# Gated delta-rule attention on eight cores: heads and token groups taken in rounds, the inverse grown on ScalarE, first and last stage rearranged

**Trace summary.** The page is one execution under the profiler, slowest core; times in us unless marked ns, Lnnn a source line. Parts: engine busy times, 40 slices in busy tenths (PEclk is TensorE's granted clock), DMA queues, the critical chain, the costliest instruction groups (busy, mean ns, idle before and its releaser), DMA issues. The chain is left out here.

```text
span 3090.0 us, 168584 instructions; the slowest of 8 cores (3057.7 to 3090.0 us)
## 1 busy us (share of the span) xinstructions
PE 2915.5 (94%) x75464; PEld 2009.5 (65%) x75464; DVE 2441.5 (79%) x6025; ACT 2068.3 (67%) x4827; POOL 1794.0 (58%) x2906
## 2 busy tenths in 40 slices
PE   6799999999999999999999999999999999999977
PEld 4466666677666666666666676666666666666633
DVE  3688888888888777887787787789999999999711
ACT  3577776677777666676676676677677777777521
POOL 1366666666666555665666665566666666666500
PEclk9799999999999889999999999999999999999878
DMA  6000000000000000000010010000100110000000
GB/s 145 26 21 21 21 20 19 19 22 22 21 21 21 16 19 19 20 26 26 23 28 26 25 28 24 28 25 28 29 27 27 29 29 27 26 28 23 10 0 7
DMA packets 140912, 79.11 MB, mean 26 GB/s; under 512 B 27536, under 2 KB 138640, under 8 KB 140192
## 3 DMA queue, kind: packets, MB, share of 16 engines
q1 hardware_dynamic: 139632, 66.16, 7.8%
q0 software_dynamic: 560, 2.16, 0.2%
HBM read 67.76 MB, written 0.52 MB: 22 GB/s over the span
## 5 line engine op out<-in xcount | busy, mean ns | idle before, releaser
L1201 POOL TENSOR_TENSOR KB<-KB,tot 128x256 f32<-128x256 f32 x768 | 535.0, 697 | 937.7 <-PE bank L677 472.0
L624 PE MATMUL bank<-hn,w_qkv 128*128 128x512 f32 (+1 forms) x1280 | 649.7, 589 | 15.2 <-DMA w_qkv<-in_L_attn_wv_dram 12.1
L1284 DVE SCALAR_TENSOR_TENSOR acc<-bank,HP,acc 128x511 f32<-128x511 f32 (+2 forms) x864 | 636.3, 736 | 3.2 <-ACT hnew L925 3.0
L1335 DVE TENSOR_TENSOR QKF<-QKF,tot 128x256 f32<-128x256 f32 (+1 forms) x768 | 527.5, 687 | 6.1
L677 PEld LDWEIGHTS bank<-QKF,KB 128*32 128x32 f32 x16384 | 182.5, 113 | 273.1 <-DVE QKF L1335 196.9
L918 ACT ACT_TABLE_LOAD x261 | 334.9, 1283 | 12.4 <-PEq L56 8.5
L1016 ACT ACTIVATE U<-bank,nD 128x128 f32<-128x128 f32 x512 | 188.3, 368 | 172.1 <-PE bank L733 171.9
L698 PEld LDWEIGHTS bank<-inv,Am 32*32 32x32 f32 x16384 | 184.5, 108 | 176.8 <-DVE inv L1343 99.9
L1194 POOL TENSOR_TENSOR tot<-tot 128x128 f32<-128x128 f32 (+4 forms) x640 | 283.7, 443 | 10.0
L677 PE MATMUL bank<-QKF,KB 128*32 128x16 f32 (+1 forms) x16384 | 235.9, 190 | 22.9 <-issue 5.6
L698 PE MATMUL bank<-inv,Am 32*32 32x16 f32 x16384 | 238.3, 182 | 17.7 <-issue 8.7
(11 more groups left out here) (226 smaller groups left out, 6432.8 us busy)
## 6 DMA issues: line engine op xcount, KB each, us to landing
w_qkv<-in_L_attn_wv_dram SPq DMA_DIRECT2D x128, 128.0 KB, 2.2
w_qkv<-in_L_attn_wk_dram SPq DMA_DIRECT2D x128, 128.0 KB, 2.2
w_fb<-in_L_attn_f_b_dram SPq DMA_DIRECT2D x128, 64.0 KB, 1.9
w_qkv<-in_L_attn_wq_dram SPq DMA_DIRECT2D x64, 128.0 KB, 2.3
w_o<-in_L_attn_wo_dram SPq DMA_DIRECT2D x32, 128.0 KB, 2.0
w_s<-in_L_attn_w_dram SPq DMA_DIRECT2D x3, 1024.0 KB, 11.9
xs<-in_L_attn_x_dram POOLq DMA_DIRECT2D x1, 2048.0 KB, 16.1
w_gb<-in_L_attn_g_b_dram SPq DMA_DIRECT2D x32, 64.0 KB, 1.8
```

Of the source, the lines that this page charges most:

```text
L624: mm = eng.matmul(bk("p" + "qkv"[n_], t)[:, first:], w_qkv[t % 2][:, n_, k, :], hn[:, k, tok], start=(k == 0), stop=(k == KD - 1))
L1201: eng.tensor_tensor(e_, e_, t_.to_broadcast([P, GROUP // (2 * m), m]), ALU.mult).then_inc(ev[f"gk{s}"], 1)
L1284: tell(eng.scalar_tensor_tensor(dst, bk("p" + x_, t)[:, 0:GROUP - sh], w_, dst, ALU.mult, ALU.add), f"{x_}t{j}")
L1335: tell(eng.tensor_tensor(o_, o_, t_.unsqueeze(1).to_broadcast([P, nf, GROUP // (2 * m), m]), ALU.mult), f"gq{s}")
```

**Starting point.**

| | us |
|---|---|
| median of 3 runs (lowest, highest) | 3092.55 (3074.57, 3097.96) |
| the profiled execution | 3091.74 |
| its span, slowest core (fastest core) | 3090.0 (3057.7) |
| busy, PE / DVE / ACT / POOL | 2915.5 / 2441.5 / 2068.3 / 1794.0 |
| mean granted TensorE clock of the slowest core | 0.955 |

**Task.**

```python
# x 2 x 2048 x 256; 32 heads of 128; everything fp32
h = layernorm(x) * (1 + ca) + sa
x = x + ga * attn(h);  h = layernorm(x) * (1 + cb) + sb
x = x + gb * ffn(h)                  # ffn: W2 @ fwht(silu(W1 h) * (W3 h)), 1024 wide

def attn(x):
    h = rmsnorm(x)
    q, k, v = (silu(causal_conv4(h @ w)) for w in (wq, wk, wv))
    g = -exp(A_log) * softplus(h @ f_a @ f_b + dt_bias);  beta = sigmoid(h @ b_w)
    q, k = l2norm(q) * 128 ** -0.5, l2norm(k)
    for t in tokens:                 # state St: 128 x 128 for each head
        St = St * exp(g[t])[:, None]
        St = St + beta[t] * outer(k[t], v[t] - k[t] @ St)
        o[t] = q[t] @ St
    o = rmsnorm(o * sigmoid(h @ g_a @ g_b)) * onorm_w
    x = x + o @ wo
    return x + (silu(rmsnorm(x) @ w1) * (rmsnorm(x) @ w3)) @ w2
```

**Patch.**

- The order of tiles. Round r holds four positions: head r of group 0, head r - 1 of group 1, head r - 2 of group 2 (history) and head r - 3 of group 3 (own). There are 35 rounds, so 140 positions for 128 tiles; 12 positions, six in the first three rounds and six in the last three, are empty and their work is left out (`on`).
- All four engines have a new order of instructions in a step, some parts moved to a neighbouring step, and the PSUM banks are given out anew.
- ScalarE copies the second product of each doubling into the inverse, whose target block is zero there, where VectorE added it. ScalarE no longer copies z + dt_bias out of PSUM; VectorE reads it there twice (clip and maximum).
- First stage: the turning and mixing of W2 is spread over the groups instead of following them; w1, w2, w3 are loaded during the middle stage, and the first tiles' k, v and f_b weights in the first stage; x of the own tokens is transposed in the first stage.
- Last stage: all is done in two halves of 256 tokens, interleaved, with the output stored by halves.

```diff
     HALF = P // 2
-    OWN = S - GROUP
+    HG = GROUP // 2
     QUART = P // 4
-    TILES = NG * HTOT
-    FULL0 = (NG - 1) * HTOT
-    QHALO0 = FULL0 - HTOT
-    assert (D, f_a.shape[1]) == (2 * P, P) and C * P == GROUP and S % GROUP == 0 and NG > 1
-
+    TILES = 4 * (HTOT + 3)
+    ORDER = [(r_ - q_, q_ - 4 + NG) for r_ in range(HTOT + 3) for q_ in range(4)]
+    assert (D, f_a.shape[1]) == (2 * P, P) and C * P == GROUP and S % GROUP == 0 and 1 < NG <= 4
+
+    def on(t):
...
+            had, w_mm, w_cp, across = (sem(n_) for n_ in ("had", "w_mm", "w_cp", "across"))
+            WORK = [("down", 0), ("down", 1), ("mix", 0), ("down", 2), ("mix", 1), ("down", 3), ("mix", 2), ("turn", 0),
+                    ("mix", 3)] + [("turn", n) for n in range(1, 8)] + [("x", k) for k in range(KD)]
+            PART = [range(0), range(0, 7), range(7, 12), range(12, 18)] if NG == 4 else [range(0, 7), range(7, 18)]
+            WBANK = (4, 6, 7)
+            DOWN_DONE = [WORK.index(("down", i)) + 1 for i in range(4)]
...
+                        eng.dma_start(W2n, W2.rearrange("(k p) n -> p k n", p=P)).then_inc(ld_W[0], 16)
                         for s_, d_ in ((W1n, W1), (W3n, W3)):
-                            eng.dma_start(s_[:, :, :], d_.rearrange("(f p) n -> p f n", p=P)).then_inc(ld_W, 16)
-                        eng.dma_start(W2n[:, :, :], W2.rearrange("(k p) n -> p k n", p=P)).then_inc(ld_W, 16)
+                            eng.dma_start(s_, d_.rearrange("(f p) n -> p f n", p=P)).then_inc(ld_W[1], 16)
                         for n_ in range(3):
                             eng.dma_start(HP[:, :, n_ * KS:(n_ + 1) * KS], conv_d[n_]).then_inc(hp_in, 16)
                         eng.dma_start(HP[:, :, 3 * KS:HPN], dt_d.unsqueeze(2)).then_inc(hp_in, 16)
-                        for s_, d_ in ((w1_s, w1), (w3_s, w3)):
-                            eng.dma_start(s_[:, :, :], d_.rearrange("(k p) n -> p k n", p=P)).then_inc(ld_f, 16)
-                        eng.dma_start(w2_s[:, :, :], w2.rearrange("(f p) n -> p f n", p=P)).then_inc(ld_f, 16)
                         eng.dma_start(n2[:, :], norm2_w.rearrange("(k p) -> p k", p=P)).then_inc(ld_f, 16)
-                        eng.dma_start(xt[:, :, :], x[OWN:, :].rearrange("(s p) d -> p s d", p=P)).then_inc(ld_f, 16)
+                        for i in range(2):
+                            cols = slice(ORDER[EARLY[i]][0] * P, (ORDER[EARLY[i]][0] + 1) * P)
+                            for n_ in (1, 2):
+                                eng.dma_start(w_qkv[i][:, n_, :, :], wqkv_d[n_][:, :, cols]).then_inc(w_in[n_][i], 16)
...
                     for g in range(NG):
                         sums(g)
                         if g < NG - 1:
                             turn_x(g + 1)
-                        for n in range(8 * g // NG, 8 * (g + 1) // NG):
-                            turn_weights(n)
+                        for j in PART[g]:
+                            weights(j)
                         low_rank(g)
-                    eng.wait_ge(h_done, NG)
-                    for i in range(4):
-                        turn_down_weights(i)
-                        if i:
-                            mix_down_weights(i - 1)
-                    mix_down_weights(3)
...
-                  (0, 0), "pz": (0, 0)}
+            BK = {"G": 4, "K0": 3, "K1": 4, "K2": 5, "K3": 5, "L0": 0, "L1": 4, "L2": 0, "L3": 5, "L4": 4, "L5": 3, "L6": 4,
+                  "O": 3, "S0": 3, "S1": 0, "S2": 5, "S3": 2, "W0": 3, "W1": 0, "W2": 5, "W3": 0, "Y1": 4,
+                  "Y2": 3, "Y3": 0, "Y4": 0, "Y5": 1, "Y6": 3, "Z1": 1, "Z2": 0, "Z3": 0, "Z4": 0, "Z5": 0,
+                  "Z6": 3, "ZS": 0, "pd": 3, "pk": 5, "pkt": 4, "pq": 3, "pqs": 4, "pss": 4, "pv": 1, "pvt":
+                  1, "pz": 2}

             def bk(name, t):
-                return bank[BK[name][t % 2]]
+                if name == "pq" and not full(t):
+                    name = "pqs"
+                return bank[BK[name]]
...
             def full(t):
-                return FULL0 <= t < TILES
+                return on(t) and group(t) == NG - 1

             def has_q(t):
-                return QHALO0 <= t < TILES
+                return on(t) and group(t) >= NG - 2
+
+            def tiles_to(t, test, step=1):
+                return sum(test(x_) for x_ in range(t, -1, -step))

             def nth(name, t):
                 per, left = SERIES.get(name, (1, 0))
-                return per * (t - FIRST.get(name, 0) + 1) - left
...
             def head(t):
-                return t % HTOT
+                return ORDER[t][0]

             def group(t):
-                return t // HTOT
+                return ORDER[t][1]

...
+                    def load_ffn(j):
+                        n_, f = j % 3, j // 3
+                        if n_ < 2:
+                            dst, src = (w1_s, w3_s)[n_], (w1, w3)[n_].rearrange("(k p) n -> p k n", p=P)
+                            eng.dma_start(dst[:, :, f * P:(f + 1) * P], src[:, :, f * P:(f + 1) * P]).then_inc(ld_f, 16)
+                        else:
+                            eng.dma_start(w2_s[:, f, :], w2[f * P:(f + 1) * P, :]).then_inc(ld_f, 16)
+
                     for i in range(-6, TILES):
+                        if 3 <= i < 3 + FT:
+                            for j in range(3):
+                                load_ffn(3 * (i - 3) + j)
+                        if on(i + 5): load_w(1, i + 5)
                         if full(i + 3): load_gb(i + 3)
+                        if on(i + 6): load_w(2, i + 6)
+                        if on(i + 6): load_fb(i + 6)
                         if has_q(i + 6): load_w(0, i + 6)
-                        if on(i + 6): load_fb(i + 6)
-                        if on(i + 6): load_w(2, i + 6)
                         if full(i + 2): load_wo(i + 2)
-                        if on(i + 6): load_w(1, i + 6)

                 @block.tensor
                 def _(eng):
                     def project(n_, k, t):
...
                     def step(i):
+                        if on(i + 3): project(1, 1, i + 3)
+                        if on(i + 2):
+                            after(eng, "kodd", i + 2)
+                            after(eng, "ktc", i + 1)
+                            after(eng, "kb0", i + 2)
+                            after(eng, "gq0", i + 2)
+                            level(1, i + 2)
+                        if on(i + 1):
+                            after(eng, "y5pc", i + 1)
+                            after(eng, "rc0", i + 1)
+                            z_product(6, i + 1)
+                        if on(i + 2):
+                            after(eng, "vtc", i + 2)
+                            after(eng, "tr0", i + 2)
+                            z_product(1, i + 2)
...
-                    def take_z(t):
-                        eng.activation(zp[:, :], bk("pz", t)[:, :], ACT.Identity,
-                                       bias=HP[:, head(t), 3 * KS:HPN]).then_inc(ev["zp"], 1)
...
+                    def take_inverse(s, t):
+                        eng.activation(blocks(flat(invT), s)[:, :, 1, :], packed(bk(f"Y{s}", t), s), ACT.Copy).then_inc(ev[f"ic{s}"], 1)
...
                     def clip_z(t):
-                        eng.tensor_scalar(zc[:, :], zp[:, :], SOFTPLUS_MAX, None, ALU.min).then_inc(ev["zc"], 1)
+                        eng.tensor_scalar(zc[:, :], bk("pz", t)[:, :], HP[:, head(t), 3 * KS:HPN], SOFTPLUS_MAX,
+                                          ALU.add, ALU.min).then_inc(ev["zc"], 1)

                     def softplus_low(t):
                         eng.scalar_tensor_tensor(u[:, :], r[:, :], -1.0, u[:, :], ALU.add, ALU.subtract).then_inc(ev["ulow"], 1)

                     def softplus_max(t):
-                        eng.tensor_tensor(r[:, :], r[:, :], zp[:, :], ALU.max).then_inc(ev["smax"], 1)
+                        eng.scalar_tensor_tensor(r[:, :], bk("pz", t)[:, :], HP[:, head(t), 3 * KS:HPN], r[:, :],
+                                                 ALU.add, ALU.max).then_inc(ev["smax"], 1)
...
-                    def grow_inverse(s, t):
-                        o_ = blocks(flat(invT), s)[:, :, 1, :]
-                        eng.tensor_tensor(o_, o_, packed(bk(f"Y{s}", t), s), ALU.add).then_inc(ev[f"up{s}"], 1)
...
+                        if on(i + 3):
+                            after(eng, "rnd", i + 3)
+                            softplus_low(i + 3)
+                        if on(i + 2):
+                            after(eng, "lvl1", i + 2)
+                            take_level(1, i + 2)
+                        if on(i + 2):
+                            after(eng, "tinit", i + 2)
+                            turn_inverse(0, i + 2)
+                        if full(i + 2): take_query_level(1, i + 2)
+                        if on(i + 2): grow_queries(1, i + 2)
+                        if on(i + 3):
+                            after(eng, "acck", i + 3)
```

(238 more changed lines are left out.)

858 lines of the change are left out of this document (374 added, 484 removed), and 5 rows, old and new, of the table BK.

**Effect.** Slower: a run takes 11.3% more time than it did.

The changed kernel takes 3427.39 us (median; 3421.28 to 3437.86) against 3084.68 us for the kernel before on the same chip: 1.113 times as long, interval 1.110 to 1.117. Every core is slower, 3389.3 to 3419.4 us where before it was 3057.7 to 3090.0. In single runs one die had a lower clock and was slower; the ratios and their intervals leave such runs out.

What follows compares the result with a forecast made beforehand. The prediction took TensorE to bound the middle stage, unevenly between history and own tiles. Its terms, -155 us for mixing, +110 for empty positions and -40 for first and last stages, summed to -85 us: 3008 us, range 2910 to 3110.

Steps and rivals of the forecast that it cites:

- The gain of mixing: Middle stage: own tiles' extra products fill some 3 us of history-tile slack; round 89.9 to 85 us, -155 us over 32 rounds.
- The clock: Middle stage, mixed rounds: the granted clock should stay nearer to full; no size of its own, within the 85 us round.
- The empty positions: Thin start and end of the middle stage: twelve added positions at some 9 us each, about +110 us.
- First stage: First stage: 13.0 us wait for first weights goes, W2's turning and mixing no longer follows the last group; together -28 us.
- Last stage: Last stage: halves cover waits for norms and for the last product of each network, -12 us.
- ScalarE in the inverse: Middle stage: VectorE loses the additions to the inverse and its load evens out; no size of its own.
- The way to the slower side: Middle stage: thin steps cost full 20 us each, 240 us; full rounds gain only 3%; near 3145 us; slower by over 1% 0.16.

**Why the prediction was wrong.**

The forecast was 3008 us, 85 us faster; the kernel is 343 us slower, 1.113 times as long. Laid over one another by ratios to the kernel before, the runs give the causes in order:

| step | ratio | us |
|---|---|---|
| history and own tiles mixed, old order of instructions, no empty positions | 1.039 | +121 |
| the six empty positions at the end | 1.072 | +100 |
| new order of instructions, banks, ScalarE's share, first and last stage | 1.090 | +57 |
| the six empty positions at the start | 1.113 | +71 |

The main cause is that the twelve empty positions leave the pipeline thin at both ends: +171 us, half of the loss, by pairs of runs that differed in these positions (the pair for the end also in waits added there). The runs are from different chips, and each ratio has an interval of 7 to 14 us to either side.

The other half lies in the full rounds, and the order of the table hides what makes it up: 94.0 us a round against 88.4 before, about 160 us over 29 rounds. At full clock the difference is only about 1 us (86.6 against 85.6). The rest, some 130 us by this estimate, goes with the clock, 0.92 in the changed kernel's rounds.

**The gain of mixing, forecast at 5 us a round or 155 us.** This is the step that failed. It compared a history tile of 21.2 us with an own tile of 26.3 us, took the small difference against 8 us more products as 3 us of hidden slack in history tiles, and let the extra products fill it. But the two weren't at the same clock. The 21.2 us are 33 tiles from this stretch of the kernel before:

```profile
1000.00:1700.00 700.00, 667.04 (x18809) 475.03 (x18810) 550.05 (x1417) 478.18 (x1134) 424.47 (x726) 0.93 0.08 23
```

There the clock was 0.93, among own tiles 0.99. (The 26.3 us, 19 starts counted in 500 us, are 26.9 us from start to start.) At full clock a history tile took 19.57 us with PE busy 18.94, an own tile 26.91 with PE busy 26.55: 7.3 us apart for 7.6 us more work. The 8 us were well judged; there was 0.6 us to fill, not 3. With the order of tiles alone changed, a round at full clock took 88.3 us against 85.6 us before, PE busy unchanged (83.6 and 83.4). TensorE, which waited 2.2 us a round, then waited 4.7 us. Most of the added wait is for VectorE: ahead of the products of a doubling level TensorE waited 2.4 us a round for VectorE's scaling of the keys and queries or its growing of the inverse, 67.5 us in 28 rounds, where the whole middle stage before had 13.2 us. A reading of this, not shown by a run: each engine runs its list of instructions in order, and a step with parts of an own tile in it is long on one engine at a place where the others have a short one. With the changed kernel's order of instructions the few mixed rounds that had full clock, in a run of it without the empty positions at the start, took 86.6 us: most of the loss was taken back, and still nothing gained. That this order adds 57 us to the whole all the same fits its lower clock. The whole kernel with the order of tiles alone changed was 121 us slower, more than 32 x 2.7 = 86 us; its rounds were compared with tiles of a trace from another chip, and the remaining 35 us aren't accounted for.

**The clock, forecast to stay nearer to full.** It went the other way, 0.955 to 0.882. Mixing alone leaves it at 0.97 in full rounds. The new order of instructions, with its banks, takes it to 0.92: run on history tiles alone, without mixing, it has 21.3 us a tile at 0.92 against 20.5 at 0.96 before, while at full clock it is no slower (19.44 against 19.57). ScalarE's new share isn't the cause: with the inverse grown on VectorE again the clock from 700 to 1500 us was 0.91. In the window from 700 to 1500 us TensorE is idle 46 us after and 33 us before, in waits of which the profile shows none over 2.6 us. The Trainium skill, "TensorE: Matmul & The Clock Gate", Part 1, "What's actually happening", says that the throttled state is the default and that activity releases it. The rows agree in kind: 0.62 where tiles are few. The Trainium skill, same page, section "A second HAM failure mode: psum-queue depth-cycling", tells of a bf16 kernel in which short idle times between groups of matmuls made the clock swing between its two levels. The rows agree in kind: 0.92 in full rounds with short waits only. That the added waits are what lowers the clock wasn't isolated by a run.

**The empty positions, forecast at 9 us each, 110 us.** The direction was right and the size short: this term of the sum was too small by 61 us. The trace before has 20.2 us for a step with one or two tiles in it; the forecast took less than half of it, and about 14 us were right. Ending with them cost 100 us and beginning with them 71 us, 14 us for a position. An own tile followed by three empty positions took 68.3 us against 26.9 in a full pipeline, at a clock of 0.62 and with TensorE busy 382 of 613 us: the rest is waiting.

**First stage, forecast at -28 us.** It gave 5 us. The wait of 13.0 us for the first weights is gone, but the weight turning and mixing, and the transposes of the own tokens' x, now sit between the groups' own work on TensorE and ScalarE. TensorE's timeline, the last group's product for beta and the first projection, before and then after:

```profile
76.13 1.87 PE L248 MATMUL bank<-bw_s,hn 128*128 128x32 f32 x16
96.60 2.07 PE L624 MATMUL bank<-hn,w_qkv 128*128 128x512 f32 x2 [12.13 <-DMA w_qkv<-in_L_attn_wv_dram]
```

```profile
84.84 1.87 PE L282 MATMUL bank<-bw_s,hn 128*128 128x32 f32 x16
90.94 3.75 PE L647 MATMUL bank<-hn,w_qkv 128*128 128x512 f32 x4 [4.23 <-PEq L59]
```

The groups end 8.7 us later, the middle stage begins 5.7 us earlier. The mixing of the weights was not a tail to be cut off; it was work to be done somewhere, and ahead of the last group it delays that group.

**Last stage, forecast at -12 us.** Right. From the start of the last output product to the end it is 3419.4 - 3304.0 = 115.4 us after, which holds both its halves, and 3090.0 - 2961.4 = 128.6 us before: 13 us less.

**ScalarE in the inverse.** The forecast counted it as relief for VectorE without a size of its own. With this work put back on VectorE, the kernel took 1.128 times the time before instead of 1.113, so the move is worth about 45 us.

The way to the slower side that the prediction named, thin steps at their full 20 us and a gain of only 3% in full rounds, pointed the right way; it too took for granted that full rounds gain. Its 3145 us don't follow from its own terms: 240 us less 3% of 32 x 89.9 us (86 us) and less 40 us at the two ends is 3207 us. The 240 us were too much, 171 us were measured.

**What to carry to other kernels.**

Before reading slack out of two stages that differ in time per tile, put them at the same granted clock: take the tiles of each stage that had it full, and compare length and busy time there. In a pipeline interleaved by hand an empty position isn't free: 14 us each here, where a tile took 20 to 27. Leave such positions out where dependencies allow and let the next tile move up: with none at the end, in the old order of instructions, the last six tiles took 146 us, with six of them 266. An order of instructions that is as quick at full clock can still lose through the clock, so judge it by the mean clock as well. And after a change of order, list the main engine's waits by what ended them: in the mixed rounds two waits for VectorE made up most of the loss at full clock.

**What the runs showed of the hardware.**

The granted clock moved with small differences in waiting: 0.97 in rounds where TensorE was busy 756 of 800 us (the order of tiles alone changed) and 0.92 where it was busy 754 of 800 (the changed kernel). The busy share doesn't tell the two apart; where in a step the waits fall may, and no run separates that.

```profile
700.00:1500.00 800.00, 755.71 (x20538) 522.83 (x20536) 670.16 (x1618) 549.36 (x1300) 488.14 (x791) 0.97 0.08 23
```

That is the window of the run with the order of tiles alone changed; its pair of the changed kernel is among the windows of the result. PEld, the loading of weights, is the column that differs more, 523 against 543 us; in the neighbouring rounds of the run with the order of tiles alone changed it was 58.1 us at a clock of 1.00 and 58.7 us at 0.98, so part of that is the clock's own doing.
